# A 3-sweep graph layer: the first sweep written out by row slabs, with a new order of products and ten slots

### What is the reference?

```python
def _lap_mul(A, x):
    d = 1.0 / jnp.sqrt(jnp.sum(A, axis=-1))
    return d[:, None] * (A @ (d[:, None] * x))
# x is 8192 x 128, adj is 8192 x 8192, all float32
h = jnp.maximum(_layernorm(x), 0.0)
z = leaky_relu(_lap_mul(adj, h) @ W1 + b1, 0.1)
d2 = maximum(sq[:, None] + sq[None, :] - 2.0 * (z @ z.T), 0.0)     # sq = sum(z * z)
S = jnp.exp(-jnp.sqrt(d2 + 1e-10) / 2.0)
S = where(rank of S in its row < 4, S, 0.0)
out = x + _lap_mul(S + adj, h) @ W2 + b2
```

### What was edited?

The loops over slabs of the first sweep are written out. A quad counts as known one slab after its own (the last three never); 31 blocks on and just above the diagonal are loaded last in their slab, kept in SBUF and multiplied in slab q + 1, when y of quad q is there. The blocks go through ten slots in place of four: four of the ring, four in the space of the high parts, two (only early in the sweep) in that of y_hi. The first sweep keeps its partial products in seven PSUM banks. The second sweep skips all blocks multiplied in the first. The diff, cut to its core:

```diff
-GROUPS = 8
-SPG = SLABS // GROUPS
-QPG = QUADS // GROUPS
+KEEP_UNTIL = (12, 11, 8)
+MOST_KNOWN = 13
+KEPT_AT = 5
+SLOTS = 10
+LOW_SLOTS_UNTIL = 12
+OPEN_BANKS = 7
...
+    def order1(t):
+        known = list(range(min(t, MOST_KNOWN)))
+        kept = [q for q in range(t, min(t + len(KEEP_UNTIL), QUADS)) if t < KEEP_UNTIL[q - t]]
+        others = [q for q in range(QUADS) if q not in known and q not in kept]
+        n = len(known) + len(others)
+        at_pos = [(i + 1) * n // len(known) - 1 for i in range(len(known))]
+        left = iter(others)
+        return [(known[at_pos.index(pos)], "known") if pos in at_pos else (next(left), "later") for pos in range(n)] \
+            + [(q, "kept") for q in reversed(kept)]
+    ADDS = QUADS - 1
+    loads1 = [(t, pos, q, kind) for t in range(SLABS) for pos, (q, kind) in enumerate(order1(t))]
+    READS1 = len(loads1)
+    load1 = {(t, q): i for i, (t, pos, q, kind) in enumerate(loads1)}
+    kind1 = {(t, q): kind for t, pos, q, kind in loads1}
+    def kept_for(q):
+        return [t for t in range(q + 1) if kind1[t, q] == "kept"]
+    mults1 = []
+    for t in range(SLABS + 1):
+        for pos in range(QUADS):
+            if pos == KEPT_AT and t:
+                mults1 += [(slab, t - 1) for slab in kept_for(t - 1)]
+            if t < SLABS and order1(t)[pos][1] == "known":
+                mults1.append((t, order1(t)[pos][0]))
+    MULTS1 = len(mults1)
+    first1 = [min(i for i, (slab, q) in enumerate(mults1) if slab == t) for t in range(SLABS)]
+    last1 = [max(i for i, (slab, q) in enumerate(mults1) if slab == t) for t in range(SLABS)]
+    closing = sorted(range(SLABS), key=lambda t: last1[t])
+    def slots1():
+        free_at = [0] * SLOTS
+        slots = []
+        for i, (t, pos, q, kind) in enumerate(loads1):
+            busy_to = q + 1 if kind == "kept" else t
+            usable = range(RING if i >= READS1 - RING else SLOTS if busy_to < LOW_SLOTS_UNTIL - 1 else 8)
+            slot = min(usable, key=lambda x: (max(free_at[x], i), x))
+            free_at[slot] = {"later": i + 3, "known": i + 5, "kept": (q + 1) * QUADS + KEPT_AT + 5}[kind]
+            slots.append(slot)
+        return slots
+    slot1 = slots1()
...
-    blocks2 = [(slab, q) for slab in range(SLABS) for q in range(known(slab // SPG), QUADS)]
+    def loads_in(slot, i=READS1):
+        return sum(x == slot for x in slot1[:i])
+    def before1(i):
+        return [j for j in range(i) if slot1[j] == slot1[i]][-1:]
+    def adds_through(i):
+        t, pos = loads1[i][:2]
+        return t * ADDS + max(pos, 1)
+    blocks2 = [(slab, q) for slab in range(SLABS) for q in range(QUADS) if (slab, q) not in mults1]
     start2 = [[b[0] for b in blocks2].index(slab) for slab in range(SLABS)] + [len(blocks2)]
     READS2 = len(blocks2)
-    assert READS1 % RING == 0 and READS2 % RING == 0
+    y_order = [q for slab, q in blocks2[:start2[1]]]
...
+        kept_high = [at(r4 + 16384 + 8192 * i, f"kept_high{i}", [P, BLOCK]) for i in range(2)]
...
+        kept_low = [at(r6 + 8192 * i, f"kept_low{i}", [P, BLOCK]) for i in range(4)]
...
+            for i, (slab, pos, q, kind) in enumerate(loads1):
+                for j in before1(i):
+                    wait_alone(sp, added, ADD_CREDIT + adds_through(j))
+                    if loads1[j][3] != "later":
+                        wait_alone(sp, multiplied, MULT_CREDIT + mults1.index((loads1[j][0], loads1[j][2])) + 1)
+                sp.dma_start(block1(i), at_blocks[slab, q, :, :]).then_inc(block_loaded[slot1[i]], 16)
...
+            def save_partial(slab):
+                act.wait_ge(multiplied, MULT_CREDIT + last1[slab] + 1)
+                nc.scalar.activation(xu[:, slab * SLAB:(slab + 1) * SLAB], bank(slab % OPEN_BANKS),
+                                     ACT.Copy).then_inc(partial_saved, 1)
...
+            def y_highs(t):
+                if t < QT * 2 + 1:
+                    y_high(t - 1)
+                elif t > LOW_SLOTS_UNTIL:
+                    y_high(t - 1)
+                elif t == LOW_SLOTS_UNTIL:
+                    for i in range(READS1):
+                        if slot1[i] >= 8 and all(slot1[j] != slot1[i] for j in range(i + 1, READS1)):
+                            act.wait_ge(added, ADD_CREDIT + adds_through(i))
+                            if loads1[i][3] != "later":
+                                act.wait_ge(multiplied,
+                                            MULT_CREDIT + mults1.index((loads1[i][0], loads1[i][2])) + 1)
+                    for q in range(QT * 2, t):
+                        y_high(q)
...
-                if slab >= SPG:
-                    nc.vector.tensor_tensor(u_sum[:, :], up, xu[:, ds(slab * SLAB, SLAB)],
-                                            ALU.add).then_inc(u_step, 1)
-                    dve.wait_ge(u_step, slab - (SPG - 1))
-                    nc.vector.tensor_tensor(u_sum[:, :], u_sum[:, :], d_row[:, :], ALU.mult).then_inc(z_scaled, 1)
-                else:
-                    nc.vector.tensor_tensor(u_sum[:, :], up, d_row[:, :], ALU.mult).then_inc(z_scaled, 1)
+                nc.vector.tensor_tensor(u_sum[:, :], up, xu[:, ds(slab * SLAB, SLAB)], ALU.add).then_inc(u_step, 1)
+                dve.wait_ge(u_step, slab + 1)
+                nc.vector.tensor_tensor(u_sum[:, :], u_sum[:, :], d_row[:, :], ALU.mult).then_inc(z_scaled, 1)
...
+            def rowsums(slab):
+                pe.wait_ge(folded, slab * 2 + (2 + TURN))
                 for c in range(QT):
-                    ins = nc.tensor.matmul(dst, hw1[:, q * QT + c, :], ring[:, slot, c * SLAB:(c + 1) * SLAB],
-                                           start=first and c == 0, stop=last and c == QT - 1)
+                    ins = nc.tensor.matmul(row_ps[:, ds(slab * QT + c, 1)], colsum[:, c * P:(c + 1) * P],
+                                           ones[:, 0:1], start=True, stop=True)
+                ins.then_inc(rowsum_ps, 1)
+            def product(slab, q):
+                m = mults1.index((slab, q))
+                if m == first1[slab]:
+                    if slab == 4:
+                        pe.wait_ge(hw_saved, 2 * BATCHES * PREPS)
+                    if slab >= OPEN_BANKS:
+                        pe.wait_ge(partial_saved, closing.index(slab - OPEN_BANKS) + 1)
+                pe.wait_ge(y_made, q + 1)
+                i = load1[slab, q]
+                arrived1(pe, i)
+                for c in range(QT):
+                    ins = nc.tensor.matmul(bank(slab % OPEN_BANKS), hw1[:, q * QT + c, :],
+                                           block1(i)[:, c * SLAB:(c + 1) * SLAB], start=m == first1[slab] and c == 0,
+                                           stop=m == last1[slab] and c == QT - 1)
                 ins.then_inc(multiplied, 1)
-            for g in range(GROUPS):
-                if g > 2:
-                    pe.wait_ge(partial_saved, SPG * (g - 2))
-                with pe.Fori(SPG * g, SPG * (g + 1)) as slab:
-                    if g * SPG < PREP_SLABS:
-                        for j in range(BATCHES):
-                            prepare(slab * BATCHES + j)
-                    dst = psum[:, ds((slab - SPG * g + SPG * (g % 2)) * SLAB, SLAB)]
-                    for pos, (q, mult) in enumerate(order1(g)):
-                        if mult:
-                            pe.wait_ge(y_made, q + 1)
-                            arrived1(pe, slab, pos)
-                            product(dst, q, pos % RING, q == 0, q == known(g) - 1)
-                    pe.wait_ge(folded, slab * 2 + (2 + TURN))
-                    for c in range(QT):
-                        ins = nc.tensor.matmul(row_ps[:, ds(slab * QT + c, 1)], colsum[:, c * P:(c + 1) * P],
-                                               ones[:, 0:1], start=True, stop=True)
-                    ins.then_inc(rowsum_ps, 1)
+            for t in range(SLABS):
+                if t:
+                    rowsums(t - 1)
+                if t < PREP_SLABS:
+                    for j in range(BATCHES):
+                        prepare(t * BATCHES + j)
+                for pos, (q, kind) in enumerate(order1(t)):
+                    if pos == KEPT_AT and t:
+                        for slab in kept_for(t - 1):
+                            product(slab, t - 1)
+                    if kind == "known":
+                        product(t, q)
+            rowsums(SLABS - 1)
...
```

More of the change, by code:

```diff
@@ L63, in build @@
     w_tiles = w_table.rearrange("(t p) d -> p t d", p=P)
[L69 to L85, removed]
@@ L87, in build @@
-    MULTS1 = mults_before(GROUPS)
-    READS1 = SLABS * QUADS
-    blocks2 = [(slab, q) for slab in range(SLABS) for q in range(known(slab // SPG), QUADS)]
+    def order1(t):
[7 more added lines that the diff above has]
+            + [(q, "kept") for q in reversed(kept)]
@@ L95, in build @@
+    assert READS2 % RING == 0 and all(q in y_order for slab, q in blocks2)
     late_quads = range(EARLY_PARTS * PART_QUADS, QUADS)
@@ L118, in build @@
```

(108 more changed lines are left out.)

### What did one profiled run look like?

How to read it: one execution, slowest core, us unless ns; L and a number is a source line. 1 busy time by engine, 2 the same in 40 slices (tenths; PEclk the granted TensorE clock), 3 DMA queues, 4 the chain that set the end, 5 groups by cost and what they waited for, 6 DMA issues and landing times.

```text
span 3034.7 us, 28028 instructions
## 1 busy us (share of the span) xinstructions
PE 2662.1 (88%) x10050; PEld 1699.2 (56%) x10050; DVE 2368.5 (78%) x1189; ACT 1383.7 (46%) x1615; POOL 1093.1 (36%) x677
## 2 busy tenths in 40 slices
PE   1344677899999999888999999999999999889995
PEld 1221223344677777555677777777777777534442
DVE  7988888777989999799978888877888888803333
ACT  2220000000577777545666666766667666402122
POOL 0000000000000000000666666777766666537776
PEclk8577899999999999999999999999999999999998
DMA  9999999999898988200444554555554544799992
GB/s 357 362 365 370 359 385 381 350 350 332 333 348 342 351 323 311 98 0 2 133 167 170 171 156 156 171 169 163 177 156 155 161 148 154 271 349 371 388 382 86
DMA packets 158554, 756.77 MB, mean 249 GB/s; under 512 B 17121, under 2 KB 55266, under 8 KB 74466
## 3 DMA queue, kind: packets, MB, share of 16 engines
q1 hardware_dynamic: 103714, 697.48, 60.9%
q0 software_dynamic: 17408, 33.57, 5.1%
q10 hardware_dynamic: 37312, 24.12, 2.6%
HBM read 721.55 MB, written 33.55 MB: 249 GB/s over the span
## 4 chain that ended last, share of the span: by engine, by line
PE 55%; DVE 17%; DMA 12%; POOL 8%; issue 5%; ACT 1%; SPq 0%; DVEq 0%; POOLq 0%; ACTq 0%
DMA ring<-at_blocks 10%; POOL gat L555 8%; PE psum L1087 8%; PE psum L1176 7%; PE psum L1177 6%; PE psum L1180 6%; PE psum L1202 6%; PE psum L1203 5%; PE psum L1208 5%; DVE ring_lo L899 3%; DVE i_all L1019 3%; PE psum L1183 3%; DVE v_all L1012 3%; DVE acc L868 3%; PE psum L1127 3%
## 5 line engine op out<-in xcount | busy, mean ns | idle before, releaser
L537 POOL TENSOR_TENSOR ring_lo<-ring,a_hi 128x1024 fp32r<-128x1024 f32 x320 | 768.6, 2433 | 598.2 <-ACT a_hi L717 598.2
L738 ACT ACTIVATE row<-psum,nsq_col 128x1536 f32<-128x1536 f32 (+1 forms) x384 | 536.2, 1399 | 475.0 <-PE psum L1183 439.3
L1012 DVE MAX8 v_all<-row 128x8 f32<-128x8192 f32 x64 | 556.2, 8691 | 214.3 <-ACT row L738 214.3
L868 DVE TENSOR_TENSOR acc<-acc,ring 128x2048 f32<-128x2048 f32 x224 | 513.9, 2294 | 84.1 <-DMA ring<-at_blocks 78.8
L1019 DVE FIND_INDEX8 i_all<-v_all,row 128x8 uint32<-128x8192 f32 x64 | 555.8, 8684 | 0.0
L1087 PE MATMUL psum<-ring,hw 128*128 128x512 f32 x896 | 439.6, 647 | 119.8 <-DMA ring<-at_blocks 119.6
L518 POOL TENSOR_TENSOR diag<-ident,deg 128x512 f32<-128x512 f32 x16 | 25.6, 1598 | 1192.2 <-PE psum L1155 1112.0
L1176 PE MATMUL psum<-z_hi 128*128 128x512 f32 x1024 | 428.4, 418 | 27.2 <-ACT row L738 25.2
L1177 PE MATMUL psum<-z_lo,z_hi 128*128 128x512 f32 x1024 | 404.9, 395 | 0.0
L1087 PEld LDWEIGHTS psum<-ring,hw 128*128 128x128 f32 x896 | 180.1, 207 | 368.8 <-issue 281.4
L899 DVE TENSOR_TENSOR ring_lo<-ring,a_hi 128x1024 fp32r<-128x1024 f32 x288 | 344.6, 1249 | 22.5 <-ACT a_hi L640 20.7
(11 more groups left out here) (118 smaller groups left out, 2825.1 us busy)
## 6 DMA issues: line engine op xcount, KB each, us to landing
ring<-at_blocks SPq DMA_DIRECT2D x592, 1024.0 KB, 5.3
ring_more<-at_blocks SPq DMA_DIRECT2D x64, 1024.0 KB, 8.1
partials<-part_out POOLq DMA_DIRECT2D x64, 256.0 KB, 4.9
hw_table<-hw_out ACTq DMA_DIRECT2D x4, 1024.0 KB, 8.6
partials<-part_out SPq DMA_DIRECT2D x16, 256.0 KB, 5.6
gat<-x ACTq DMA_DIRECT2D x16, 256.0 KB, 13.6
part_in<-partials ACTq DMA_DIRECT2D x16, 256.0 KB, 14.0
gat<-w_table,i_all POOLq DMA_INDIRECT x256, 5.6
```

Of the source, the lines that this page charges most:

```text
L537: nc.gpsimd.tensor_tensor(ring_lo[:, k % RING, here], block[:, here], high3(k, hf).bitcast(f32), ALU.subtract).then_inc(pool_lo_made, 1)
L738: nc.scalar.activation(rows[t % 2][:, start * SLAB:(start + size) * SLAB], bank(GROUP_BANKS * (n % 2), size), ACT.Identity, scale=2.0, bia ...
L868: nc.vector.tensor_tensor(acc[:, :], acc[:, :], ring[:, pos % RING, :], ALU.add).then_inc(added, 1)
L1012: nc.vector.max(v_all[:, t, :], rows[t % 2][:, :]).then_inc(max_found, 1)
```

### How long did it take before?

| | before |
|---|---|
| median of 3 runs | 3043.3 us (3038.57 to 3047.37) |
| profiled execution, its own time | 3036.76 us |
| its span | 3034.7 us |
| TensorE matmuls busy | 2662.1 us, 88% |
| VectorE busy | 2368.5 us, 78% |
| ScalarE busy | 1383.7 us, 46% |
| GpSimd busy | 1093.1 us, 36% |
| read from HBM | 721.55 MB |
| block loads into the ring | 592 |

### What did the forecast say?

Both sweeps over the matrix were taken to run close to what the transfers give. From 3043 us, less 95 saved in the second sweep, plus 12 for fuller TensorE slabs and 3 for the rest, came 2963 us, range 2920 to 3005.

### Did it help?

About level: a run takes 0.27% less time than it did.

The changed kernel takes 3033.8 us (median of 20 runs, 3029.5 to 3045.7) against 3043.4 us (20 runs, 3035.6 to 3051.3), a ratio of 0.9973 with a 95% interval of 0.9963 to 0.9983. It is faster, by 0.27%, where 2.6% was forecast; a change within 0.3% had been given a chance of 0.03. The profiled execution took a span of 3031.2 us.

A forecast was written before the change was run, and what follows sets the result against it.

The forecast's parts named there:

- the term of 3 us: First sweep: two or three kept products in a row and a lower-clock start, less the deeper buffer's gain, together cost 3 us.
- the second sweep saves 95 us: Second sweep: reading 108 blocks in place of 144 was taken to save 95 us.
- The two bounds, 90 and 109 us: Second sweep, 36 blocks fewer: 109 us at 3.02 us each if transfers pace it, 90 us at 2.50 if VectorE does.
- three or four more full slabs of TensorE cost 12 us: First sweep, from slab 9: three or four more slabs at 340 GB/s cost 3.5 us each, about 12 us.
- The way to a slower kernel that was named: First sweep: transfers stand still during 31 kept products, 107 us come back, ending at 3058 us; slower by over 0.3%: 0.07.
- The clock: First sweep: a start at a lower clock may cost some more, counted within the joint 3 us.

### Why was the prediction wrong?

Forecast were 2963 us with a range of 2920 to 3005; measured were 3033.8 us against 3043.4 before, outside the range and an eighth of the gain. The step that failed is the term of 3 us for what the new products and the ten slots do to the early slabs.

**The main cause.** In slabs 1 to 3 of the first sweep the stream of loads stops once in each for some 20 to 25 us, and these three slabs together became 76.7 us longer (227.3 us against 150.6). Two things make the stop together. TensorE works in order, and the change kept the four steps that make h @ W at the head of each early slab, ahead of the products with the new kept and known blocks; these steps could start only at 97.6 us, when h was there, and took 16.7 us, so a product whose y was ready at 89.0 us ran at 114.2 us. And the list that gives each load its slot, fixed in advance, took that product as done by load 26 (slab 1, position 10) and sent load 26 to its slot, although four of the ten slots had not been used yet; the queue of loads keeps its order, so everything behind it stood too, and from 98 to 118 us the transfers ran at 28 GB/s. Both halves were shown by runs. With the kept products put ahead of those steps the kernel took 2985.3 us, and with one further correction of the list 2973.9. With the order left alone and one block kept in slabs 0 to 3, a corrected list alone took the kernel from 3045.1 to 2985.9 us. The list alone was not tried with all blocks kept.

**That the second sweep saves 95 us** was right: 473.3 us became 378.2, 95.1 us, 2.64 us a block, between the 2.50 us of VectorE's two subtractions and the 3.02 us of a transfer. The two bounds, 90 and 109 us, came from the trace; the 95 between them was a choice without a working, so that it was met to 0.1 us is luck.

**That three or four more full slabs of TensorE cost 12 us** came out in size: slabs 4 to 15 took 573.0 us in place of 560.3, 12.7 us more. In part that is luck. Slabs 9 to 12 took 16.8 us more, slabs 4 to 8 took 4.3 us more, and slabs 13 to 15 took 8.4 us less. Nor does a TensorE that is full lower the rate by itself, as the forecast had it: from 750 to 850 us it was busy all the time and the transfers ran at 367 GB/s. What held slabs 9 to 12 was not tested.

**The term of 3 us**, for two or three kept products in a row and a start at a lower clock, less what a deeper buffer gives back, is the step that failed. It was sized without asking what stands ahead of those products on TensorE, or when the list lets a load take their slots. Slabs 0 to 3 cost 82.4 us more, not 3. The material was in view: the kernel before put the two known blocks of slabs 2 and 3 at the last odd positions, 13 and 15, and the change deals the known blocks evenly, from position 5 on in slab 2 and from 3 on in slab 3, and puts the kept products at position 5, with the making of h @ W still first in the slab.

**The way to a slower kernel that was named** (kept blocks leave four slots for the stream, and it stands still during each of 31 products, 107 us) had the kind of loss, but not its place or reason. (Its 3058 us leaves out the 12 us of the sum; with them it is 3070.) There is one long stop a slab in slabs 1 to 3. It is no shortage of slots: with one block kept in place of three in slabs 0 to 3, slabs 1 to 3 still took 74.9, 74.1 and 69.8 us. Nor is it the time of a product: the one waited for in slab 1 took 3.60 us. From slab 4 on, where up to six kept blocks leave four slots, the stream ran at 365 GB/s.

**The clock** was counted as a small cost and was not the cause. It was 0.68 from 60 to 300 us against 0.70 before. Extra matmuls in TensorE's wait left the time at 3033.8 us, though they did not raise the clock over the steps that followed in slab 1, so that run alone would not rule it out. Two products do: the one waited for in slab 1 took 3.60 us, and with the kept products put ahead of the making of h @ W the same one took 6.56 us, and that slab fell from 73.9 to 53.6 us.

**Without the stop** (kept products first, and the list corrected for known blocks) the kernel comes to 2973.9 us, inside the forecast range and 11 us above the forecast. Still open: slab 0 took 5.2 to 5.8 us more in the changed kernel and in all five variants, though no product runs in it; its transfers ran at 281 and then 367 GB/s in the first two stretches of 20 us, where they had run at 319 and 392. Open too are the 10 us by which the median fell, which the two sweeps do not hold. No run was made for either.

### What carries over to other kernels?

When a buffer is freed by an engine that works in order, the price of holding it can be set by what stands ahead on that engine and not by how long the freeing instruction takes (here 25 us against 3.60): list that engine's order first. When slots are dealt in advance, the guess of when each comes free is a promise that a queue in order will wait for; with other slots free, a guess on the early side cost 20 to 25 us a slab here, and with a late one no such stop was left. And count a gain and its price by stage: here 95.1 us won in one and 95.2 lost in the other looked like a change that does nothing.

### What did the runs show of the hardware?

Keeping TensorE busy early in a wait did not pay. With 24 extra matmuls at the start of slabs 1 to 3 the mean granted clock from 68 to 98 us rose from 0.50 to 0.73. Then TensorE stood 14.77 us, and over the next 20 us the mean clock was 0.73, against 0.84 without the extra work. Of the four products with W in slab 1 the first two took 3.78 us each, as at the lower of the two levels (1.2 GHz), and the later ones 1.99 us:

```profile
97.64 1.11 PE L1128 MATMUL psum<-ident,hs 128*128 128x128 f32 x4 [14.77 <-ACT hs L625]
...
104.97 3.78 PE L1132 MATMUL psum<-w,hT 128*128 128x256 f32 x8 [0.90 <-ACT hT L631]
```

In the changed kernel only the first took 3.78 us. The second slow product is not to be put down to the extra work, for the kernel before, which has none, shows it too:

```profile
99.88 3.78 PE L1080 MATMUL psum<-w,hT 128*128 128x256 f32 x8 [0.91 <-ACT hT L596]
```
